# The combine of the expert results for ten of sixteen blocks, on GpSimd in place of VectorE

**Profiler page.** One profiled execution on the slowest core, in us unless ns is written; L12 is line 12 of the kernel. 1 busy time (PEld: TensorE's weight loads), 2 busy tenths in 40 slices (PEclk: granted clock), 3 DMA queues, 4 the chain that ended last, 5 costly groups with the idle time before them and its releaser, 6 DMA issues. The chain is left out here.

```text
span 1087.2 us, 26851 instructions
## 1 busy us (share of the span) xinstructions
PE 753.1 (69%) x8150; PEld 674.4 (62%) x8151; DVE 749.9 (69%) x3464; ACT 432.1 (40%) x1481; POOL 432.9 (40%) x570
## 2 busy tenths in 40 slices
PE   2226114435268989889896898989879899449990
PEld 2125113325168878787786787878778788349980
DVE  5492447878887786877777787878878787463313
ACT  0332222232200836555560463727407456206650
POOL 7290110010003735456440663735237364117760
PEclk8558556566655979999996797969859888659995
DMA  9950000000000111111112122132122222203213
GB/s 165 148 174 1 10 10 11 11 10 19 10 11 16 45 45 34 43 39 49 34 36 52 39 64 74 51 84 45 44 57 58 58 75 56 50 19 81 62 45 101
DMA packets 69969, 55.31 MB, mean 51 GB/s; under 512 B 9089, under 2 KB 62785, under 8 KB 69890
## 3 DMA queue, kind: packets, MB, share of 16 engines
q1 hardware_dynamic: 57186, 32.11, 13.9%
q0 software_dynamic: 10624, 21.26, 7.5%
q10 hardware_dynamic: 2080, 1.05, 0.3%
HBM read 32.22 MB, written 19.01 MB: 47 GB/s over the span
## 5 line engine op out<-in xcount | busy, mean ns | idle before, releaser
L591 POOL DMA_INDIRECT xg<-h_dram,take_row x162 | 159.8, 987 | 199.1 <-DVE give_row L1311 147.1
L599 POOL DMA_INDIRECT y_dram<-y_out,give_row x162 | 163.8, 1011 | 143.6 <-ACT y_out L737 109.5
L729 ACT ACTIVATE hid<-ps_h,w_cur 128x128 f32<-128x128 f32 x648 | 185.2, 383 | 0.0
L952 PE MATMUL ps_y<-w_sb,hid 128*128 x1296 | 175.5, 279 | 6.6 <-ACT y_out L737 5.2
L944 PE MATMUL ps_h<-x_T,w_cur 128*128 128x128 f32 x1296 | 175.6, 280 | 5.6 <-ACT hid L729 4.9
L944 PEld LDWEIGHTS ps_h<-x_T,w_cur 128*128 128x128 f32 x1296 | 166.9, 199 | 14.2 <-issue 13.3
L952 PEld LDWEIGHTS ps_y<-w_sb,hid 128*128 128x128 f32 x1296 | 159.3, 194 | 10.2 <-issue 9.7
L1318 DVE COPY w_cur<-w_sb 128x516 f32 x162 | 72.2, 446 | 98.6 <-ACT hid L729 93.1
L717 ACT ACTIVATE wgt<-cross,small 128x1 f32<-128x1 f32 (+3 forms) x192 | 60.4, 314 | 135.4 <-DVE small L1394 134.8
L573 POOL TENSOR_TENSOR rstd<-mv,eps_t 128x4 f32<-128x4 f32 x32 | 6.8, 213 | 253.7 <-DVE mv L1134 185.1
L723 ACT ACTIVATE x_T<-ps_x 128x128 f32<-128x128 f32 x162 | 45.1, 279 | 133.6 <-PE ps_x L937 133.5
(11 more groups left out here) (225 smaller groups left out, 1435.8 us busy)
## 6 DMA issues: line engine op xcount, KB each, us to landing
yc<-y_dram SPq DMA_DIRECT2D x32, 256.0 KB, 3.3
x_sb<-in_L_attn_feature_dram SPq DMA_DIRECT2D x32, 128.0 KB, 10.6
h_dram<-h_row SPq DMA_DIRECT2D x16, 256.0 KB
out_dram<-yc SPq DMA_DIRECT2D x64, 64.0 KB
ring_rows<-v_rows SPq DMA_DIRECT2D x48, 64.0 KB
xg<-h_dram,take_row POOLq DMA_INDIRECT x162, 2.6
y_dram<-y_out,give_row POOLq DMA_INDIRECT x162, 2.3
w_sb<-in_L_ffn_W_dram SPq DMA_DIRECT2D x1, 2048.0 KB, 10.5
```

What stands on the lines that cost most here:

```text
L591: pool.indirect_dma_start(xg[:, q, :], None, h2_dram[0:TOK * (blk0 + nb), :], bass.IndirectOffsetOnAxis(take_row[:, tile0 + n:tile0 + n + ...
L599: pool.indirect_dma_start(y_dram, bass.IndirectOffsetOnAxis(give_row[:, tile0 + n:tile0 + n + 1], 0), y_out[:, q, :], None).then_inc(s_giv ...
L729: m = act.activation(hid[:, i % 2, f, :], ps_h[:, i % 2, 128 * f:128 * (f + 1)], ACT.Relu, bias=w1_cur[:, i % 3, F + f:F + f + 1])
L952: pe.matmul(ps_y[:, 0:128], hid[:, i % 2, f, :], w2_sb[:, e, f, :], start=(f == 0), stop=False)
```

**Timings so far.**

| what | before |
|---|---|
| time, median of 3 runs | 1089.56 us |
| span of the profiled execution | 1087.2 us |
| busy, TensorE matmul | 753.1 us (69%) |
| busy, VectorE | 749.9 us (69%) |
| busy, ScalarE | 432.1 us (40%) |
| busy, GpSimd | 432.9 us (40%) |
| combine on VectorE, four forms of 64 operations each | median 281, 346, 284 and 288 ns |
| 700 to 760 us: TensorE, VectorE, ScalarE, GpSimd busy | 53.93, 47.89, 31.43, 28.87 us |
| starts of the `ps_x` matmul of four tiles in a row | 745.45, 747.90, 750.36, 752.83 us |
| starts of three scatters in a row | 743.99, 746.57, 749.21 us |

**Reference program.**

```python
x = L0_attn_feature                                    # [32, 256, 128]
h = _layernorm(x) * (1 + ca) + sa
x = x + ga * _L0_attn_ref(h, ...)                      # a scan over 192 tokens with a window of 64
h = _layernorm(x) * (1 + cb) + sb
x = x + gb * _L0_ffn_ref(h, ...)                       # 8 experts, top 2 of them per token
...
# _L0_ffn_ref: y = relu(x @ W1 + b1) @ W2 + b2 of the two chosen experts, times their gates, summed
```

**Patch.** GpSimd combines blocks 0 to 9, those of the scan iterations 7 to 11. It takes the block's 4 groups in one operation of 128x512, so five operations instead of sixteen: the two gate products, their sum, the product with `g_ffn` and the sum with `x_sb`. They stand in its order behind the gather and scatter of a tick, for the first block of the pair in ticks 3 to 7, for the second in ticks 11 to 15. SyncE waits on a semaphore of GpSimd for the stores of these blocks. VectorE keeps the combine of blocks 10 to 15.

```diff
             def store_result(blk):
-                sp.wait_ge(s_res, blk + 1)
+                if blk < N_POOL_CMB:
+                    sp.wait_ge(s_pool_res, blk + 1)
+                else:
+                    sp.wait_ge(s_res, blk + 1 - N_POOL_CMB)
...
-            def body(blk, key, it):
+            def combine(i, blk):
+
+                b = blk % 2
+                y1, y2 = yc[:, b, 0, :, :], yc[:, b, 1, :, :]
+                g1, g2 = (v[:, G * blk:G * (blk + 1)].unsqueeze(2).to_broadcast([128, G, D])
+                          for v in (g1_all, g2_all))
+                if i == 0:
+                    pool.wait_ge(s_yc[b], 32 * (blk // 2) + 32)
+                    pool.tensor_tensor(y1, y1, g1, ALU.mult).then_inc(s_pool_cmb, 1)
+                elif i == 1:
+                    pool.tensor_tensor(y2, y2, g2, ALU.mult).then_inc(s_pool_cmb, 1)
+                elif i == 2:
+                    pool.wait_ge(s_pool_cmb, 4 * blk + 2)
+                    pool.tensor_tensor(y1, y1, y2, ALU.add).then_inc(s_pool_cmb, 1)
+                elif i == 3:
+                    pool.wait_ge(s_pool_cmb, 4 * blk + 3)
+                    pool.tensor_tensor(y1, y1, g_ffn[:, :, :], ALU.mult).then_inc(s_pool_cmb, 1)
+                else:
+                    pool.wait_ge(s_pool_cmb, 4 * blk + 4)
+                    pool.tensor_tensor(y1, y1, x_sb[:, blk, :, :], ALU.add).then_inc(s_pool_res, 1)
+
+            def body(blk, key, it, comb=()):
...
                     if 0 <= t - DONE < k:
                         scatter(key, it * k + t - DONE)
+                    for half, done in enumerate(comb):
+                        if 0 <= t - 3 - 8 * half < 5:
+                            combine(t - 3 - 8 * half, done)
...
                 for s in range(s0, s1):
-                    body(s + NSLOT - 1, key, s - s0)
+                    first = None if comb is None else CHUNKS[comb][0] + 2 * (s - s0)
+                    body(s + NSLOT - 1, key, s - s0, () if first is None else (first, first + 1))
...
                 with dve.Fori(s0, s1) as s:
                     tile = s * k + (STREAMS[key][3] - s0 * k) if key else 0
-                    pair = ()
-                    if comb is not None:
-                        first = CHUNKS[comb][0]
-                        assert first % 2 == 0
-                        pair = [(s * 2 + (first - 2 * s0 + b), b, s + (first // 2 - s0)) for b in range(2)]
-                    body(s, s + NSLOT - 1, True, key, s - s0, tile, pair)
+                    body(s, s + NSLOT - 1, True, key, s - s0, tile, ())
...
+N_POOL_CMB = TAIL[0][2][0]
```

More of the change, by code:

```diff
@@ L358, in adaln_block_kernel @@
         s_cmb = sem("s_cmb")
+        s_pool_cmb = sem("s_pool_cmb")
+        s_pool_res = sem("s_pool_res")
         s_res = sem("s_res")
@@ L619, in body @@
                         scatter(key, it * k + t - DONE)
+                    for half, done in enumerate(comb):
+                        if 0 <= t - 3 - 8 * half < 5:
+                            combine(t - 3 - 8 * half, done)
             for blk in range(NSLOT - 1):
                 body(blk, None, 0)
-            for n, (s0, s1, chunk, _, _) in enumerate(SEGMENTS):
+            for n, (s0, s1, chunk, _, comb) in enumerate(SEGMENTS):
                 key = ("seg", n) if chunk is not None else None
@@ L1326, in combine @@
                 if i >= G:
-                    dve.wait_ge(s_cmb, 15 * blk + i - G + 1)
+                    dve.wait_ge(s_cmb, 15 * (blk - N_POOL_CMB) + i - G + 1)
                 if i < G:
```

**After the run.** The edit cost 4.3% of the run time.

The changed kernel takes 1135.99 us (median of 4 runs, 1134.26 to 1138.88) against 1089.11 us before (median of 4 runs, with one run more than above): ratio 1.0428, 95% interval 1.04 to 1.0456, that is 47 us slower. The prediction was 1092 us, with a range that ended at 1105.

The account below looks back on a forecast made before the run. In the last five scan iterations TensorE, GpSimd and VectorE were taken to run close together. Sum: 1089.6 - 15 (combine off VectorE) + 9 (late second rstd) + 8 (VectorE held up), about 1092 us, range 1078 to 1105.

Parts of the forecast that it names:

- VectorE beside a long GpSimd operation: 8 us allowed.: Scan iterations with a combine: ten GpSimd operations hold up VectorE, allowed 1.6 us per iteration, 8 us in all.
- a bound, up to 12.7 us per iteration: Most that the ten GpSimd operations of an iteration, 1.27 us each, could hold VectorE up in the scan.
- The GpSimd and VectorE operations may exclude each other.: In SBUF, VectorE operations with two SBUF inputs and GpSimd ones reading SBUF exclude each other; cited, not yet shown by runs.
- The combine costs VectorE's path 3 us per iteration, 15 us in all.: Last five scan iterations: of 9.6 us of VectorE work leaving each, only some 3 us lie on the path; about 15 us.
- The 9.6 us of VectorE work per iteration: VectorE work leaving each of the last five scan iterations: 32 operations of about 0.3 us.
- the reference iteration of 58.05 us: Scan iteration without a combine, set against 61.36 us for a later one with a combine and the same 14 tiles.
- GpSimd comes late with the second rstd, 9 us in all.: Last five scan iterations: GpSimd delayed some 4.2 us, so ScalarE waits 1.7 us per iteration, some 9 us in five.
- Faster with 0.40, at best 1078 us.: Whole kernel: operations run side by side without loss, tiles in flight absorb the late rstd, 1078 us; chance of faster 0.40.

**Why the prediction was wrong.**

**The main cause.** While GpSimd runs a combine operation of 128x512, VectorE can't finish operations with two inputs in SBUF, nor its small scalar multiplication and its weight copies: beside 47 of the 50 GpSimd operations one of them is stopped, and an operation of 64 columns takes 2.07 us in place of 0.26. In the five iterations with a combine this adds 73 us to VectorE's operations (held time: what each took over the median of its shape in a kernel without a combine), and ScalarE's wait for VectorE in the scan's steps grows from 51.4 to 99.3 us. VectorE's busy time there rises from 280.0 to 325.9 us, although the combine that left had taken 24 us of it. It isn't the time that GpSimd is occupied that does it: with powers of 4 and 5 columns in the same places, which occupy it for 60.2 us as the combine did for 59.5, VectorE had 4.7 us of held time and the kernel took 1.0077 of the time before; with the combine 1.0428. With the same combine operations half as wide it was 34.7 us of held time and 1.0115. In the traces the five iterations take 399.8 us with the combine, 359.0 with the powers and 347.6 with nothing in its place. So the hold accounts for some 41 to 52 us of the time.

**"VectorE beside a long GpSimd operation: 8 us allowed."** This is the step that failed. The prediction named a bound, up to 12.7 us per iteration, and then took an eighth of it without a row that spoke for so little. Measured are 14.6 us of held time per iteration (73 / 5), above that bound, and 41 to 52 us of the time. The bound was too low because it counted only the operations' own durations: at this width the stopped VectorE operations start 0.47 us (median) before the recorded GpSimd one.

**"The GpSimd and VectorE operations may exclude each other."** The Trainium skill, SBUF — State Buffer, section "Who interferes with whom", says that a VectorE operation with two SBUF inputs contends with a GpSimd operation that reads SBUF but not with one that only writes, and that a VectorE copy or scalar operation in a 2-port mode contends with GpSimd and blocks fully. The traces agree in both halves: beside the combine 32 of 47 stopped operations had two inputs, and beside memsets in its place, which only write, none of 41 had, 38 being the scalar operation of 17 columns and 3 the copy. That these two kinds ran in a 2-port mode no trace here says. Eleven reductions and reciprocals that ran beside a memset took their normal time; beside the combine hardly any came to run, as the stopped operation stood ahead of them. The prediction cited the rule and gave it no part in the sum.

**"The combine costs VectorE's path 3 us per iteration, 15 us in all."** Twice too high. With the combine left out altogether the kernel took 0.9934 of the time before, 7 us less. Two readings were off. The 9.6 us of VectorE work per iteration was a sum of durations whose records overlap; the busy time that goes is 4.8 us. And the reference iteration of 58.05 us had a granted clock of 0.94; with the combine gone iterations take 59.3 us at 0.88, with or without results to store. TensorE is the fullest engine in them (53.3 to 54.1 us of 59.3), which speaks for it as what sets that floor, but no run shows it.

**"GpSimd comes late with the second rstd, 9 us in all."** In the changed kernel this did not happen. GpSimd arrives 0.63 to 1.17 us before VectorE's statistics in all five iterations, and ScalarE never waits for the second rstd: the hold delays VectorE by more than the combine delays GpSimd. GpSimd also waits as long for tile results to scatter as before the change (58.6 us, 58.2 before). The argument holds only where VectorE isn't held. With the powers ScalarE waited 7.4 us for the second rstd in the five iterations, near the 9 predicted, and the kernel took 1.4% more than with nothing in the combine's place, 16 us (11.5 us by the five iterations in the traces). What else makes up that loss was not taken apart.

**"Faster with 0.40, at best 1078 us."** Even a free GpSimd would not have got there: without any combine the gain is 7 us. From that floor to the changed kernel are 5.0%, 54 us. As the late rstd is absent from the changed kernel, the loss with the powers can't simply be taken off these 54 us, which is why the hold is given as 41 to 52 us, by the traces.

**What stays open.** The 73 us of held time cost 52 us at most, as part of it falls where nothing waits for VectorE: 25 of the 47 stopped operations are steps of the scan, 19 belong to the epilogue and 3 are weight copies. TensorE's busy time in the five iterations, for the same matmuls, is 309.1 us before, 303.2 with no combine, 306.3 with the powers and 321.7 after. It follows the granted clock (the 674 matmuls of the last of them take 62.1 us at 0.85 and 55.2 at 0.95), and how much of the loss passes through the clock was not separated.

**What to carry to other kernels.**

Before work is moved from VectorE to GpSimd, list the VectorE operations that run beside it: here those with two SBUF inputs, copies and scalar operations stopped for each wide GpSimd operation, by 1.5 us each (73 us over 50), while the move took only 24 us of busy time off VectorE. The move pays only if the first is less than the second. Look in the trace after for short VectorE operations that last as long as a GpSimd one; VectorE's own waits don't show them, but the waits of others for VectorE grow. Work that is added to an engine makes it late only if the engine that it waits for isn't made later still. And what an engine gives up is read from its busy time over a stretch, not from a sum of durations. A floor that is read from another stretch holds only at the granted clock of that stretch.

**What the runs showed of the hardware.**

- The hold is longer than the GpSimd operation in the record: VectorE operations that start up to 0.8 us before it are stopped too (690.16 against 690.85 beside the combine, 692.68 against 693.44 beside a memset), while GpSimd still shows the indirect DMA before it. Beside the 128x512 operations the held VectorE operation then ends within 0.3 us of the GpSimd one, in 47 of 47 cases. Why it begins early wasn't tried.
- Beside 128x256 operations (0.75 us on average) the held time per GpSimd operation is 0.69 us, under half of the 1.46 us at 128x512, and beside 32 of the 50 it is shared by two VectorE operations in a row.
- How long a GpSimd operation runs says nothing of whether it holds: a power of 4 columns runs for 1.12 us and held nothing, a memset of 128x1024 runs for 0.97 us, and the VectorE operations stopped beside it last 0.9 to 2.0 us, 0.7 to 1.6 us more than usual.
- A product with a gate that is broadcast along the columns takes GpSimd 1.05 us at 128x512, one of two full inputs 1.28 us.
- The granted clock of TensorE in the iteration ahead of the first combine, whose work did not change, was 0.94 in the kernel before and 0.88 in the changed one and in all four of the experiments, and the iteration took 59.2 us for 58.05; what brings that about is open.
